# Attention masks of two transformer stacks: from a TensorE matmul per score bank to a ScalarE write, with a new order of steps and shared, once-cleared stack buffers

## The chip, the cores and the metric

The kernel runs on the 8 cores of one Trainium2 chip. Every core works on its own run of tokens, without talking to the others. The metric is the device time in microseconds of the slowest core. A core has a matmul engine (TensorE, PE in the rows), VectorE (DVE), ScalarE (ACT), GpSimd (POOL) and SyncE (SP), which here issues the DMAs. Each runs its own list of instructions in order; semaphores make one wait for another. Matmuls write PSUM, eight banks of 128 lanes x 512 fp32 numbers.

## The reference

Input x is (2, 1024, 128). The reference adds half of a deep network F to x, then a sliding-window attention, then half of the same F again, each on a layernormed x:

```python
x = x + 0.5 * F(layernorm(x))
x = x + window_attention(layernorm(x))     # 16 heads of 8, keys i-32 .. i
x = x + 0.5 * F(layernorm(x))

def F(x):                                  # the same weights both times
    for i in range(6):
        x = attn_layer(shift_tokens(x), Wqkv[i], q_scale[i], k_scale[i], Wo[i]) + x
        x = ffn_layer(shift_tokens(x), ln_g[i], ln_b[i], W1[i], b1[i], W2[i], b2[i]) + x
    return x
```

`attn_layer` projects to q, k and v of 16 heads of 64 numbers, divides q and k of each head by their norm, applies scales and a rotary turn, takes scores q.k * 8 in blocks of 32 queries against their own 32 keys and the 32 before, sets what lies outside the window to minus infinity, and takes a softmax, the weighted sum of v and a product with Wo. `ffn_layer` is layernorm, 128 to 2 x 341, a * gelu(gate), back to 128. `shift_tokens` moves the upper half of the features by one token.

## The kernel before

**Split.** Four cores share a row of 1024 tokens. Each computes the tokens it stores and, ahead of them, those that its layers look back on. The first network ("first stack", names f1_, shown as f_) works on 6, 5, 5, 5, 5 and 4 tiles of 128 tokens in its six layers, the second on 4, 3, 3, 3, 3 and 3. Tiles 1 and 3 are edge tiles: there a token before the row's start may lie, which is multiplied away by `keep` (L946, L999). The residual xT lies turned in SBUF, features in lanes.

**Phases.** Load of the input; `layernorm_to_columns` (L184) and first stack; `add_half_of_columns`; layernorm; `window_attention`; layernorm and second stack; half of it added; store. Each phase is a block: all engines meet at its end. The input's load and the layernorm are such blocks too. In the layernorm's block of each stack GpSimd clears five buffers of the stack (`clear`, L497): kT, x1T, v_tok and v_win, and a constant.

**A step.** Inside a stack the tiles of all layers form one list. The loop of each engine goes over steps i, and in one step works on parts of tile i (projection, norm, rotary turn), of tile i - 1 (scores, softmax, weighted values) and of tile i - 2 (Wo, residual, feed-forward). The order of the calls in these loops is written by hand, for each engine apart. Each part of q, k and v is done in two halves of 8 heads, 0 and 1. For tile i:
- TensorE projects a half of q, k or v into PSUM bank 0, 1 or 2 (L558). ScalarE squares q and k (L761, L768), VectorE multiplies them with cos and sin (L867, L869) and sums the squares (L891, L899). GpSimd adds the two products (L1043, L1049), takes the root in 12 small instructions (L114 to L136) and scales (L1061). The transposes `turn_q`, `turn_k` (L617, L626; QT0, QT1, KT0, KT1 in the table of tenants) turn the result, ScalarE copies it to qT and kT (L783, L793).
- ScalarE copies v to v_tok (L776), and SyncE moves it in five DMAs for each half to v_win, laid out by windows of keys (L522 to L525).
- `scores(i, g)` for half g writes bank 3 + g: first a matmul of an identity with the table pair_masks, 128x512 in bf16, which fills the bank with 0 or -1e30 (L570), then 16 small matmuls of 32 columns that add q.k to it (L579). VectorE takes the maximum (L906) and `lower` writes the scores less maximum to probs (L914), which frees the bank. ScalarE takes the exponential (L800), `turn_probs` turns the result (L635; PT0, PT1), ScalarE copies it (L806), and `times_v` makes the weighted values in three parts (L650; V0, V1, V2). VectorE divides by the sum (L925, L928), `turn_output` (L661; OT0, OT1) and a copy (L813) follow.
- Wo (L673), residual (L939, L940), turn (L683), layernorm with GpSimd's part `ln_root` (L1086, L1088), turn (L693), copy with scale (L824), up (L707), gelu (L834), gate (L983), down (L719) and residual (L994, L995).

Banks 5 to 7 are shared in turn by all the transposes, the weighted values and the feed-forward ("tenants"): `tenants_of_step` lists them in TensorE's order, and a tenant waits for the reader of the one three places before it. Exponential and gelu have different tables on ScalarE, so each step has two ACT_TABLE_LOADs. SyncE's queue has the moves of v in order of tiles, and between them the weights of the next layer, two buffers of each.

Of the kernel before, what the change touches and what calls it, by code (L numbers as in the profile page):

```python
# [22 lines left out]
P = 128  # L23
# [160 lines left out]
def layernorm_to_columns(nc, base, xT, ident, psum, name, first, scratch=None, sync=None, gpsimd=None, shifted=False, keep=None):  # L184


    with ExitStack() as ctx:  # L187
# [67 lines left out]
def add_half_of_columns(nc, base, xT, ident, psum, half_turned, half_added, before, first):  # L255


    with ExitStack() as ctx:
# [11 lines left out]
        def _(dve):  # L270
            for k, t in enumerate(tiles):
# [3 lines left out]
                dve.scalar_tensor_tensor(row, halves, 0.5, row, ALU.mult, ALU.add).then_inc(half_added, 1)  # L275


class Plan:
# [24 lines left out]
    def tenants_of_step(self, i):  # L303
# [15 lines left out]
            ("V2", i - 1),  # L319
            ("OT0", i - 1),  # L320
            ("QT0", i),
# [58 lines left out]
def stack(nc, dram, const, base, xT, psum, name, plan, load_constants=None, constants_loaded=None):  # L380
# [3 lines left out]
    with ctx:  # L384
# [3 lines left out]
        def sem(n):  # L388
            return ctx.enter_context(nc.semaphore(f"{name}_{n}"))
# [8 lines left out]
        x1T = sb("x1T", [P, WINDOW + COLUMNS + 1])  # L398
# [8 lines left out]
        kT = sb("kT", [P, PAIRS, 2, 2 * P])  # L407
        v_tok = sb("v_tok", [P, 2, 2, PAIRS * VALUES])
        v_win = sb("v_win", [P, 2, BLOCKS, 2, PAIRS * VALUES])
# [8 lines left out]
        lvare, rstd, minus_half = (sb(x, [P, 2]) for x in ("lvare", "rstd", "minus_half"))  # L418
# [9 lines left out]
        exp_done, pT_done, oT_done, xnT_done, gate_done = (sem(x) for x in ("exp_done", "pT_done", "oT_done", "xnT_done", "gate_done"))  # L428
# [6 lines left out]
        zeroed, tables_done, newton, q_added, k_added, q_normed, k_normed = (  # L435
            sem(x) for x in ("zeroed", "tables_done", "newton", "q_added", "k_added", "q_normed", "k_normed"))
# [1110 lines left out]
```

## Time and profile before

| | us |
|---|---|
| median of 3 runs | 1044.55 (1044.01 to 1063.2) |
| the profiled execution | 1044.8 |
| its span, first to last instruction, slowest core | 1043.0 |
| spans of the eight cores | 1034.9 to 1043.0 |

| engine | busy us | share |
|---|---|---|
| TensorE | 929.1 | 89% |
| GpSimd | 799.5 | 77% |
| VectorE | 779.0 | 75% |
| ScalarE | 677.5 | 65% |

The span has the first stack from about 24 to 590 us, the window attention from 598 to 648 and the second stack from 665 to 1040. In the stacks the granted clock of TensorE is 1.00 nearly throughout. Busy times of small instructions leave out the gaps between them (GpSimd's root has 11 such gaps), so a GpSimd at 87% of a stretch can be without a pause. The duration of a matmul in a row covers its way through the array, so that rows of TensorE overlap; the time that one costs is read from start to start.

### The profile page before, as it was taken

Reading aid. Unit: us, or ns where it says so; the run is one execution under the profiler, and the core shown is the slowest. Engines: PE = TensorE matmul, PEld = TensorE weight load, DVE = VectorE, ACT = ScalarE, POOL = GpSimd, SP = SyncE. Lnnn points to the kernel's source line nnn. Section 1 sums busy time; section 2 is a strip of 40 time slices with the busy share of each in tenths; the row PEclk is TensorE's granted clock in tenths of the full one; section 3 lists DMA queues with packets and bytes.
Section 4 is the critical chain, followed back from the end, with each engine's and each line's share of the span. In section 5 each row is a group of like instructions: output and inputs, shape, how many; then the busy total and the mean of one; then the engine's idle time right before and its main releaser. Section 6 shows DMA issues by size and latency. Waiting matters only on the chain. (4 is left out here: it accounts for less than half of the span.)

```text
span 1043.0 us, 29634 instructions; the slowest of 8 cores (1034.9 to 1043.0 us)
## 1 busy us (share of the span) xinstructions
PE 929.1 (89%) x10507; PEld 663.5 (64%) x10554; DVE 779.0 (75%) x1649; ACT 677.5 (65%) x1307; POOL 799.5 (77%) x1720
## 2 busy tenths in 40 slices
PE   1599999999999999799998497389999999999986
PEld 0267677677767766467776366157767777676764
DVE  6478888878888887678886444768887888888873
ACT  1366776767678676567867274258676777867773
POOL 5788888888888888788886041688888888888870
PEclk9999999999999999899999897699999999999997
DMA  4822241325424243132212000442143434333220
GB/s 121 228 63 64 60 130 47 105 60 129 104 51 118 66 104 108 42 104 54 68 48 62 1 1 27 157 108 62 50 129 104 128 105 123 104 113 99 68 63 8
DMA packets 59912, 88.28 MB, mean 85 GB/s; under 512 B 10876, under 2 KB 30584, under 8 KB 58232
## 3 DMA queue, kind: packets, MB, share of 16 engines
q1 hardware_dynamic: 59768, 86.39, 30.5%
q8 instruction: 87, 1.43, 0.6%
q14 instruction: 57, 0.47, 0.2%
HBM read 36.10 MB, written 0.20 MB: 35 GB/s over the span
## 5 line engine op out<-in xcount | busy, mean ns | idle before, releaser
L558 PE MATMUL psum<-f_w_qkv,xT 128*128 128x512 f32 x580 | 302.1, 619 | 7.0 <-PEq L187 3.3
L1061 POOL TENSOR_TENSOR f_qk<-f_straight,f_rnorm 128x512 f32<-128x512 f32 x192 | 197.7, 1051 | 0.2
L867 DVE TENSOR_TENSOR f_straight<-psum,f_turn_tables 128x512 f32<-128x512 f32 x192 | 131.3, 684 | 85.6 <-ACT f_squares L768 85.5
L793 ACT ACTIVATE f_kT<-psum 64x512 f32<-64x512 f32 x196 | 116.2, 593 | 84.1 <-PE psum L626 83.0
L813 ACT ACTIVATE f_oT<-psum 128x512 f32<-128x512 f32 x94 | 56.4, 601 | 145.5 <-PE psum L661 145.5
L869 DVE TENSOR_TENSOR f_crossed<-psum,f_turn_tables 128x512 f32<-128x512 f32 x192 | 130.6, 680 | 0.0
L1049 POOL TENSOR_TENSOR f_straight<-f_straight,f_crossed 128x512 f32<-128x512 f32 x98 | 124.8, 1273 | 5.2 <-DVE f_crossed L869 5.2
L558 PEld LDWEIGHTS psum<-f_w_qkv,xT 128*128 128x128 f32 x580 | 93.6, 194 | 50.7 <-issue 39.1
L1043 POOL TENSOR_TENSOR f_straight<-f_straight,f_crossed 128x512 f32<-128x512 f32 x94 | 119.9, 1276 | 0.0
L579 PE MATMUL psum<-f_kT,f_qT 128*32 128x128 f32 x3008 | 102.3, 277 | 8.6 <-ACT f_kT L793 1.3
L673 PEld LDWEIGHTS psum<-f_oT,f_w_o 128*128 128x128 f32 x752 | 90.8, 192 | 23.9 <-issue 21.8
L650 PE MATMUL psum<-f_v_win,f_pT 128*32 128x130 f32 x3008 | 102.7, 275 | 3.4 <-DVE xT L999 2.2
L579 PEld LDWEIGHTS psum<-f_kT,f_qT 128*32 128x32 f32 x3008 | 76.9, 110 | 27.7 <-issue 27.6
L673 PE MATMUL psum<-f_oT,f_w_o 128*128 128x128 f32 x752 | 91.9, 275 | 2.6 <-issue 2.6
L650 PEld LDWEIGHTS psum<-f_v_win,f_pT 128*32 128x32 f32 x3008 | 78.7, 108 | 22.7 <-issue 13.9
L906 DVE TENSOR_REDUCE f_neg_top<-psum 128x8 f32<-128x512 f32 x94 | 64.5, 686 | 29.9 <-PE psum L579 29.4
L928 DVE TENSOR_TENSOR f_o_tok<-psum,f_rtotal 128x384 f32<-128x384 f32 x141 | 72.4, 513 | 14.3
L707 PE MATMUL psum<-f_xnT,f_w 128*128 128x128 f32 (+1 forms) x564 | 76.2, 286 | 1.8 <-ACT f_xnT L824 1.8
L707 PEld LDWEIGHTS psum<-f_xnT,f_w 128*128 128x128 f32 (+1 forms) x564 | 65.6, 181 | 11.1 <-issue 11.1
L617 PEld LDWEIGHTS psum<-ident,f_qk 128*128 128x128 f32 x376 | 46.1, 143 | 39.8 <-issue 28.9
L626 PE MATMUL psum<-ident,f_qk 128*128 128x128 f32 x392 | 64.4, 288 | 7.8 <-POOL f_qk L1061 7.8
L768 ACT ACTIVATE f_squares<-psum 128x512 f32<-128x512 f32 x98 | 59.3, 605 | 15.5 <-PE psum L558 14.6
(136 smaller groups left out, 1889.4 us busy)
## 6 DMA issues: line engine op xcount, KB each, us to landing
f_v_win<-f_v_tok SPq DMA_DIRECT2D x282, 130.0 KB, 2.4
f_w_qkv<-in_Wqkv SPq DMA_DIRECT2D x12, 1024.0 KB, 7.4
f_v_win<-f_v_tok SPq DMA_DIRECT2D x188, 65.0 KB, 2.0
f_w_qkv<-in_Wqkv SPq DMA_DIRECT2D x12, 512.0 KB, 8.7
f_w_o<-in_Wo SPq DMA_DIRECT2D x12, 512.0 KB, 5.0
f_w<-in_W SPq DMA_DIRECT2D x12, 341.0 KB
f_qk_scales<-in_qk_scales SPq DMA_DIRECT2D x12, 128.0 KB, 3.6
f_w<-in_W SPq DMA_DIRECT2D x12, 128.0 KB
```

The source lines that it names most:

```text
L558: nc.tensor.matmul(psum[:, "qkv".index(what), :], xT[:, column(t):column(t) + P], w_qkv[:, l % 2, at:at + 512], start=True, stop=True).the ...
L579: last = nc.tensor.matmul(s_bank(g)[rows, at:at + P], qT[:, j, rows], keys, start=False, stop=True, skip_group_check=True, tile_position=( ...
L650: last = nc.tensor.matmul(bank[rows, at:at + 2 * VALUES], pT[:, j, rows], v_win[:, i % 2, b, :, j * VALUES:(j + 1) * VALUES], start=True, ...
L673: last = nc.tensor.matmul(bank[:, 0:size * P], w_o[:, l % 2, j, :], oT[:, j, 0:size * P], start=(j == 0), stop=(j == 7))
L707: last = nc.tensor.matmul(bank[0:m, part * 2 * P:part * 2 * P + wide], w_1[:, l % 2, at:at + m], xnT[:, 0:wide], start=True, stop=True, sk ...
L793: last = nc.scalar.activation(kT[r, 4 * half:4 * half + 4, h2, at:at + P], bank[r], ACT.Copy)
L867: dve.tensor_tensor(by_head(straight[:, c, :]), by_head(bank), cos.unsqueeze(1).broadcast_to([P, 8, DHEAD]), ALU.mult)
L869: return dve.tensor_tensor(halves(crossed[:, c, :]), halves(bank)[:, :, ::-1, :], sines, ALU.mult)
L928: dve.tensor_tensor(by_head(o_tok[:])[:, heads, :], bank[:, :, 0:DHEAD], spread(rtotal[:, heads], [P, 2 * (end - first), DHEAD]), ALU.mult ...
L1043: pool.tensor_tensor(straight[:, 2 * half, :], straight[:, 2 * half, :], crossed[:, 2 * half, :], ALU.add).then_inc(q_added, 1)
L1049: pool.tensor_tensor(straight[:, 2 * half + 1, :], straight[:, 2 * half + 1, :], crossed[:, 2 * half + 1, :], ALU.add).then_inc(k_added, 1)
L1061: return pool.tensor_tensor(by_head(qk[:, c, :]), by_head(straight[:, c, :]), spread(rnorm[:, at:at + 8], [P, 8, DHEAD]), ALU.mult)
```

## The change

- The mask is no matmul any more, except for the first tile with scores of each stack: ScalarE writes the table's part to the bank with a Copy (`mask(i, g)`, once `lower` of the tile before has read that bank), and the 16 small matmuls add to it. They wait for `masked` instead of `lowered`.
- The order of the calls changes on four engines. Much of it is where the loop begins: calls for tile i at the end of a step instead of calls for tile i - 1 at the start of the next. What really changes places is shown below.
- kT, x1T, v_tok, v_win and the constant are allocated once for both stacks. kT, x1T and the constant are cleared by GpSimd in the block of the input's load, v_win in two halves by ScalarE (there, and in the first layernorm's block, behind its squares), v_tok by GpSimd in the first layernorm's block. The second stack clears nothing.
- A semaphore that nobody waited for (`half_added`) is gone.

```diff
@@ layernorm_to_columns
                 nc.scalar.activation(square[:, g, :], centred[:, g, :], ACT.Square).then_inc(squared, 1)
+            if scalar:
+                scalar(act)
@@ Plan.tenants_of_step
             ("V2", i - 1),
+            ("QT0", i),
             ("OT0", i - 1),
-            ("QT0", i),
             ("OT1", i - 1),
@@ stack: scores
-                wait(pe, lowered, plan.of_half(i, g) - 2)
                 pe.wait_ge(qT_done, plan.of_half(i, g))
                 pe.wait_ge(kT_done, plan.of_key_half(i, g))
-                nc.tensor.matmul(s_bank(g), ident16[:], pair_masks[:, pair_mask_at(plan.tile[i], s)], start=True, stop=False, skip_group_check=True)
+                if plan.of_half(i, g) <= 2:
+                    nc.tensor.matmul(s_bank(g), ident16[:], pair_masks[:, pair_mask_at(plan.tile[i], s)], start=True, stop=False, skip_group_check=True)
+                else:
+                    pe.wait_ge(masked, plan.of_half(i, g) - 2)
@@ stack: ScalarE
+            def mask(i, g):
+                if not plan.whole(i) or plan.of_half(i, g) <= 2:
+                    return
+                act.wait_ge(lowered, plan.of_half(i, g) - 2)
+                nc.scalar.activation(s_bank(g), pair_masks[:, pair_mask_at(plan.tile[i], i % 2)], ACT.Copy).then_inc(masked, 1)
@@ stack: VectorE, the loop
-                rotate_k(i, 1)
                 top_of(i - 1, 1)
                 gated(i - 2, 0)
                 gated(i - 2, 1)
+                gated(i - 2, 2)
                 lower(i - 1, 1)
-                gated(i - 2, 2)
                 norm_k(i, 1)
+                rotate_k(i, 1)
@@ stack: GpSimd, the loop
...
-                add_k(i - 1, 0)
-                root(i - 1, 0)
-                add_k(i - 1, 1)
-                add_q(i - 1, 0)
-                scale_k(i - 1, 0)
+                add_k(i, 0)
+                root(i, 0)
+                add_q(i, 0)
+                scale_k(i, 0)
+                scale_q(i, 0)
+                add_k(i, 1)
+                root(i, 1)
@@ stack
-        def clear(pool):
-            pool.memset(minus_half[:], -0.5).then_inc(zeroed, 1)
-            pool.memset(kT[:], 0.0).then_inc(zeroed, 1)
-            pool.memset(x1T[:], 0.0).then_inc(zeroed, 1)
-            pool.memset(v_tok[:], 1.0).then_inc(zeroed, 1)
-            pool.memset(v_win[:], 0.0).then_inc(zeroed, 1)
@@ macaron: block of the input's load
+            @block.gpsimd
+            def _(pool):
+                pool.memset(kept["kT"][:], 0.0).then_inc(zeroed, 1)
+                pool.memset(kept["x1T"][:], 0.0).then_inc(zeroed, 1)
+                pool.memset(kept["minus_half"][:], -0.5).then_inc(zeroed, 1)
+
+            @block.scalar
+            def _(act):
+                act.wait_ge(cleared, 1)
+                act.activation(kept["v_win"][:, 0, :, :, :].rearrange("p b h x -> p (b h) x"), no_values, ACT.Copy)
@@ macaron
+        def clear_rest_of_v(act):
+            act.activation(kept["v_win"][:, 1, :, :, :].rearrange("p b h x -> p (b h) x"), no_values, ACT.Copy).then_inc(cleared, 1)
+            act.wait_ge(cleared, 2)
+
+        def ones_of_v(pool):
+            pool.memset(kept["v_tok"][:], 1.0).then_inc(zeroed, 1)
```

`no_values` is xT, cleared just before and not yet written, read as zeros; `cleared` counts 1 when VectorE has cleared it.

TensorE, before, from a step's scores of half 1 to the turned output. L558 is a projection, L635 the turned probabilities, L719 the feed-forward's way down, L650 the weighted values, L661 the turned output, L617 the turned q:

```order
L570 MATMUL psum<-pair_masks,ident 128x512
L579 MATMUL psum<-f_kT,f_qT 32x128 x16
L707 MATMUL psum<-f_xnT,f_w 128x128 x4
L707 MATMUL psum<-f_xnT,f_w 85x128 x2
L558 MATMUL psum<-f_w_qkv,xT 128x512 x2
L635 MATMUL psum<-ident,f_probs 128x128 x4
L719 MATMUL psum<-f_hidden,f_w 128x128 x3
L635 MATMUL psum<-ident,f_probs 128x128 x4
L650 MATMUL psum<-f_v_win,f_pT 32x130 x32
L558 MATMUL psum<-f_w_qkv,xT 128x512
L661 MATMUL psum<-ident,f_o_tok 128x128 x4
L617 MATMUL psum<-ident,f_qk 128x128 x4
```

TensorE, with the change, the same place (L550 projection, L629 turned probabilities, L713 way down, L644 weighted values, L611 turned q, L655 turned output):

```order
L573 MATMUL psum<-kT,f_qT 32x128 x16
L701 MATMUL psum<-f_xnT,f_w 128x128 x4
L701 MATMUL psum<-f_xnT,f_w 85x128 x2
L550 MATMUL psum<-f_w_qkv,xT 128x512
L629 MATMUL psum<-ident,f_probs 128x128 x4
L713 MATMUL psum<-f_hidden,f_w 128x128 x3
L629 MATMUL psum<-ident,f_probs 128x128 x4
L644 MATMUL psum<-v_win,f_pT 32x130 x12
L550 MATMUL psum<-f_w_qkv,xT 128x512
L644 MATMUL psum<-v_win,f_pT 32x130 x20
L611 MATMUL psum<-ident,f_qk 128x128 x4
L550 MATMUL psum<-f_w_qkv,xT 128x512
```

The mask matmul ahead of the scores is gone. Of the two projections behind the way up (q1 and v1) the second stands behind the first 12 matmuls of the weighted values. Turned q (QT0) stands ahead of the projection k0.

ScalarE, before, from the table load for gelu to the turned probabilities (L834 gelu, L776 copy of v0, L800 exponential, L806 copy of the turned probabilities, L761 square of q1):

```order
L834 ACT_TABLE_LOAD
L834 ACTIVATE f_gate<-psum,f_ffn_cols 128x128
L776 ACTIVATE f_v_tok<-psum 128x8x64
L834 ACTIVATE f_gate<-psum,f_ffn_cols 128x128
L834 ACTIVATE f_gate<-psum,f_ffn_cols 85x128
L800 ACT_TABLE_LOAD
L800 ACTIVATE f_probs<-f_probs 128x512
L806 ACTIVATE f_pT<-psum 128x512
L761 ACTIVATE f_squares<-psum 128x512
L806 ACTIVATE f_pT<-psum 128x512
```

ScalarE, with the change, the same place, and on to the masks (L835 gelu, L801 exponential, L807 copy of turned probabilities, L770 copy of v0, L755 square of q1, L777 copy of qT, L795 mask, L814 copy of turned output):

```order
L835 ACT_TABLE_LOAD
L835 ACTIVATE f_gate<-psum,f_ffn_cols 128x128 x2
L835 ACTIVATE f_gate<-psum,f_ffn_cols 85x128
L801 ACT_TABLE_LOAD
L801 ACTIVATE f_probs<-f_probs 128x512
L807 ACTIVATE f_pT<-psum 128x512
L770 ACTIVATE v_tok<-psum 128x8x64
L755 ACTIVATE f_squares<-psum 128x512
L807 ACTIVATE f_pT<-psum 128x512
L777 ACTIVATE f_qT<-psum 128x512
L795 ACTIVATE psum<-pair_masks 128x512
L814 ACTIVATE f_oT<-psum 128x4x128 x2
```

The copy of v0 stood between two gelus and stands behind the first copy of turned probabilities. Both table loads are where they were. A mask follows the copy of qT's half 0; the other follows the copy of kT's half 0.

## Rows read from the trace of the kernel before

**Rows 1.** Busy time of each engine in one stretch (start:end, length, then busy us).

```profile
120.00:160.00 40.00, 39.69 (x468) 28.92 (x460) 32.49 (x73) 28.08 (x51) 34.63 (x81) 1.00 0.34 98
```

**Rows 2.** Timeline of TensorE, one step: start, us, engine line op, operands, count.

```profile
311.43 0.66 PE L626 MATMUL psum<-ident,f_qk 128*128 128x128 f32 x4
...
314.52 0.38 PE L570 MATMUL psum<-pair_masks,ident 128*128 128x512 bf16 x1
...
314.83 1.08 PE L579 MATMUL psum<-f_kT,f_qT 128*32 128x128 f32 x32
...
317.27 1.88 PE L558 MATMUL psum<-f_w_qkv,xT 128*128 128x512 f32 x4
...
320.10 0.60 PE L635 MATMUL psum<-ident,f_probs 128*128 128x128 f32 x4
...
320.63 2.20 PE L650 MATMUL psum<-f_v_win,f_pT 128*32 128x130 f32 x64
...
322.76 1.12 PE L558 MATMUL psum<-f_w_qkv,xT 128*128 128x512 f32 x2
...
329.47 0.66 PE L626 MATMUL psum<-ident,f_qk 128*128 128x128 f32 x4
...
330.08 1.02 PE L558 MATMUL psum<-f_w_qkv,xT 128*128 128x512 f32 x2
```

**Rows 3.** Timeline of ScalarE, the same step; in brackets the idle time ahead.

```profile
312.12 1.20 ACT L793 ACTIVATE f_kT<-psum 64x512 f32<-64x512 f32 x2 [1.60 <-PE psum L626]
...
316.87 0.59 ACT L776 ACTIVATE f_v_tok<-psum 128x512 f32<-128x512 f32 x1
...
317.35 0.61 ACT L834 ACTIVATE f_gate<-psum,f_ffn_cols 128x128 f32<-128x128 f32 x2
...
317.98 1.28 ACT L800 ACT_TABLE_LOAD   x1
...
319.28 0.63 ACT L800 ACTIVATE f_probs<-f_probs 128x512 f32<-128x512 f32 x1
...
324.36 0.60 ACT L813 ACTIVATE f_oT<-psum 128x512 f32<-128x512 f32 x1 [2.99 <-PE psum L661]
```

**Rows 4.** Timeline, 410 to 413 us: ScalarE's exponential and the transposes behind it.

```profile
411.41 0.63 ACT L800 ACTIVATE f_probs<-f_probs 128x512 f32<-128x512 f32 x1
...
412.18 0.63 PE L635 MATMUL psum<-ident,f_probs 128*128 128x128 f32 x4 [0.24 <-ACT f_probs L800]
```

**Rows 5.** Timeline of GpSimd, its first instruction on the moments, three of 18 steps.

```profile
92.38 0.22 POOL L1086 TENSOR_SCALAR f_lvare<-f_moments 128x1 f32<-128x1 f32 x1 [0.24 <-DVE f_moments L963]
...
330.88 0.22 POOL L1086 TENSOR_SCALAR f_lvare<-f_moments 128x1 f32<-128x1 f32 x1 [0.23 <-DVE f_moments L963]
...
404.97 0.22 POOL L1086 TENSOR_SCALAR f_lvare<-f_moments 128x1 f32<-128x1 f32 x1 [0.97 <-DVE f_moments L963]
```

**Rows 6.** Timeline of VectorE and GpSimd at the entries of both stacks.

```profile
0.96 0.73 DVE L1419 MEMSET xT<- 128x801 f32 x1 [0.96 <-PEq L1539]
...
5.55 0.95 DVE L205 TENSOR_REDUCE f_in_mean<-base 128x6 f32<-128x768 f32 x1 [3.86 <-PEq L1408]
...
6.54 2.54 DVE L207 TENSOR_SCALAR f_in_mean<-f_in_mean 128x6 f32<-128x6 f32 x1
...
11.50 7.06 POOL L502 MEMSET f_v_win<- 128x8320 f32 x1
...
11.62 6.96 DVE L163 TENSOR_SCALAR f_in_rstd<-f_in_var 128x6 int32<-128x6 int32 x1
...
648.88 2.81 DVE L207 TENSOR_SCALAR f_in_mean<-f_in_mean 128x4 f32<-128x4 f32 x1
...
654.22 6.96 DVE L163 TENSOR_SCALAR f_in_rstd<-f_in_var 128x4 int32<-128x4 int32 x1
```

**Rows 7.** Timeline of VectorE, layernorm ahead of the window attention.

```profile
594.71 0.17 DVE L163 TENSOR_SCALAR ln_rstd<-ln_var 128x4 int32<-128x4 int32 x1
```

**Rows 8.** DMA issues, 640 to 670 us: count, size, median us to landing.

```profile
f_w_qkv<-in_Wqkv SPq DMA_DIRECT2D x2, 1024.0 KB, 7.5
```

More of the change, by code:

```diff
@@ L252, in layernorm_to_columns, with add_half_of_columns @@
             block.gpsimd(gpsimd)
-def add_half_of_columns(nc, base, xT, ident, psum, half_turned, half_added, before, first):
+def add_half_of_columns(nc, base, xT, ident, psum, half_turned, before, first):
     with ExitStack() as ctx:
@@ L274, in _ @@
                 halves = psum[:, k, 0:3 * P].rearrange("p (s d) -> p s d", s=2)[:, :, 0:64]
[L275 removed]
+                dve.scalar_tensor_tensor(row, halves, 0.5, row, ALU.mult, ALU.add)
 class Plan:
@@ L396, in stack @@
         qk_scales = sb("qk_scales", [P, 2, 4 * DHEAD])
-        x1T = sb("x1T", [P, WINDOW + COLUMNS + 1])
+        x1T, kT, v_tok, v_win, minus_half = (kept[x] for x in ("x1T", "kT", "v_tok", "v_win", "minus_half"))
         turn_tables = sb("turn_tables", [P, 2, 4 * DHEAD])
@@ L417, in stack @@
         stats, moments = sb("stats", [P, 2, 6]), sb("moments", [P, 2, 2])
-        lvare, rstd, minus_half = (sb(x, [P, 2]) for x in ("lvare", "rstd", "minus_half"))
+        lvare, rstd = sb("lvare", [P, 2]), sb("rstd", [P, 2])
         xn_tok = sb("xn_tok", [P, 2, P])
@@ L850, in _ @@
                 evac_p(i - 1, 0)
+                evac_v(i, 0)
                 square_q(i, 1)
                 evac_p(i - 1, 1)
+                evac_q(i, 0)
+                mask(i, 0)
                 evac_o(i - 1, 0)
-                evac_q(i, 0)
                 evac_o(i - 1, 1)
@@ L857, in _ @@
                 evac_k(i, 0)
+                mask(i, 1)
+                square_q(i + 1, 0)
+                evac_v(i, 1)
+                evac_k(i, 1)
+                square_k(i + 1, 1)
+                evac_q(i, 1)
+                exps(i, 0)
+                evac_ffn_columns(i - 1)
+                gelu(i - 1, 0)
+                gelu(i - 1, 1)
         @block.vector
@@ L1401, in macaron @@
         }
+        kept = {
+            "x1T": sb("x1T", [P, WINDOW + COLUMNS + 1]), "kT": sb("kT", [P, PAIRS, 2, 2 * P]),
+            "v_tok": sb("v_tok", [P, 2, 2, PAIRS * VALUES]), "v_win": sb("v_win", [P, 2, BLOCKS, 2, PAIRS * VALUES]),
+            "minus_half": sb("minus_half", [P, 2]),
+        }
         psum = ctx.enter_context(nc.psum_tensor("psum", [P, 8, 512], FP32))
-        x_arrived, tables_arrived, others_arrived, stored, cleared, half_turned, half_added = (
-            ctx.enter_context(nc.semaphore(n)) for n in ("x_arrived", "tables_arrived", "others_arrived", "stored", "cleared", "half_turned", "half_added"))
+        x_arrived, tables_arrived, others_arrived, stored, cleared, zeroed, half_turned = (
+            ctx.enter_context(nc.semaphore(n)) for n in ("x_arrived", "tables_arrived", "others_arrived", "stored", "cleared", "zeroed", "half_turned"))
+        no_values = xT[:, 0:PAIRS * VALUES].unsqueeze(1).broadcast_to([P, 2 * BLOCKS, PAIRS * VALUES])
         OTHERS = [n for n in const if n not in ("ident", "tables")]
@@ L1431, in constants_loaded @@
                 eng.wait_ge(others_arrived, 16 * len(OTHERS))
[L1433 to L1434 removed]
+        def clear_rest_of_v(act):
[3 more added lines that the diff above has]
+            pool.memset(kept["v_tok"][:], 1.0).then_inc(zeroed, 1)
+        stack(nc, dram, const, base, xT, psum, "f1", Plan("first"), kept, load_constants, constants_loaded, ones_of_v, clear_rest_of_v)
+        add_half_of_columns(nc, base, xT, const["ident"], psum, half_turned, 0, TILES - LAYER_TILES["attention"][0])
         layernorm_to_columns(nc, base, xT, const["ident"], psum, "ln2", TILES - LAYER_TILES["attention"][0])
         window_attention(nc, dram, const, base, xT, psum)
[L1437 to L1438 removed]
+        stack(nc, dram, const, base, xT, psum, "f2", Plan("second"), kept)
+        add_half_of_columns(nc, base, xT, const["ident"], psum, half_turned, LAYER_TILES["attention"][0], TILES - OUT_TILES)
         with ExitStack() as store:
```

47 lines of the change are left out of this document (14 added, 33 removed).

## The prediction, made before the changed kernel ran

> **What bounds the kernel now.** First the busy times of 40 us in the middle of the first stack [rows 1]: TensorE is busy 39.69 of 40 us at the full granted clock, GpSimd 34.63, VectorE 32.49, ScalarE 28.08. So within the stacks the step of a tile costs what TensorE needs for it. Then one step on TensorE in order of time [rows 2]. The transposes KT1 of one tile start at 311.43 and those of the next at 329.47: a plain step takes 18.04 us, and its rows show no wait. Third, ScalarE in the same step [rows 3]: it idles 2.99 us ahead of the copies of the turned output, so it is no bound by its sum. But from 312.12 to the end of the second exponential at 319.91 it works without a pause, two table loads in it, and TensorE's PT1 (the second turn of the probabilities) starts at 320.10, 0.19 us after that. Where PT1 does visibly wait for that exponential, it starts 0.14 us after its end (411.41 + 0.63 = 412.04, and 412.18) [rows 4]. So PT1 has some 0.05 us of slack, whatever ScalarE's average says. Fourth, GpSimd [rows 5]: its only wait in the plain step is 0.23 us for the moments, so its own floor is 18.04 - 0.23 = 17.8 us a step. Steps with an edge tile are longer: 17 steps lie between 92.38 and 404.97, 18.39 us each. Last, the entries of the stacks [rows 6]: TensorE idles there, and VectorE's layernorm sets the end. Its tiny L207 takes 2.54 and 2.81 us and L163 6.96 both times. The first L163 ends at 18.58, and GpSimd's memset of v_win at 11.50 + 7.06 = 18.56. In the layernorm ahead of the window attention, where GpSimd clears nothing, L163 takes 0.17 us [rows 7].
>
> **The masks.** 90 of 94 mask matmuls go. One starts at 314.52 and the scores behind it at 314.83 [rows 2]: 0.31 us. The other of a step has no row of its own and is priced as this one: 0.62 us of TensorE a step, all on the path. ScalarE gets 90 writes of 128x512. No such write is in the trace; nearest is its copy of 128x512: 0.48 us from start to start (316.87 to 317.35), 0.59 by its row [rows 3]. Two of them, 1.0 us (1.2 at most), stand behind the copies of half 0 of q and of k, where a pause of 2.99 and then one of 1.60 us lie [rows 3]. The bank of each was read by VectorE's lower of the tile before, most of a step earlier, and the scores come later than both. I cost them at nothing; without the pauses they would cost that 1.0 us, and below zero they can't be, as nothing is taken from ScalarE.
>
> **The new order.** The projection v1 moves from ahead of PT0 to behind the first part of the weighted values, V0. It is the same matmul pair, so its 0.86 us (1.88 for two projections, 1.02 for one [rows 2]) leaves the stretch from KT1 to PT1 and enters the one from PT1 to the next KT1. On ScalarE the copy of v0 leaves the busy stretch and goes behind the first copy of turned probabilities.
> - TensorE alone would now go from KT1 to PT1 in 8.67 (311.43 to 320.10) - 0.31 - 0.86 = 7.50 us.
> - ScalarE can't follow. From KT1's start to the end of the second exponential was 8.48 us; less the copy's 0.48 it is 8.00, and 0.14 later PT1 can start: 8.14. The rest is still in it: copies of kT and qT, a square, the first exponential, the normalised columns, table load, three gelus, table load, second exponential. So **PT1 waits 0.64 us in each step**; this is what is late next.
> - From PT1 to the next KT1 it was 9.37 us (320.10 to 329.47); now 9.37 - 0.31 + 0.86 = 9.92. The split of the weighted values puts two more changes between 32-column and full matmuls into it. A projection behind the weighted values has 1.12 us and another 1.02 [rows 2], so these cost 0 to 0.2 us.
>
> A plain step becomes 8.14 + 9.92 = 18.06 to 18.26 us, against 18.04: what the masks give turns into a wait. I take 18.16, +0.12; an edge step has the same two stretches and changes as much. For some 40 full steps that is +5 us, between +1 and +9. VectorE's lower of half 1 now stands behind the third gate too; it has from the last gelu's end (317.96) to the exponential's start (319.28) for these two: hidden, and if not, some tenths of a step. On GpSimd the scaling of half 0 comes ahead of an addition of half 1, the sum is the same. The copy of v0 comes 3 us later, and with it its five moves on SyncE's queue; V0 of that tile is a step away, and without that cover it would wait for the moves. No weight load is ahead of them that wasn't.
>
> **Clearing once.** Second stack: the five memsets go, so L207 falls from 2.81 and L163 from 6.96 to 0.17 each (L207 taken as L163): -9.4 us. The next cover is the load of weights: it lands 7.5 us after its issue at the block's start [rows 8], about when the layernorm would now be done, so at most some tenths come back. First stack: kT, x1T and the constant are cleared while the input arrives, v_win goes to ScalarE, and only v_tok's memset (2080 numbers a lane, 1.8 us at v_win's 7.06 for 8320) lies beside the layernorm. L163 gives 6.8. L207 starts 1.0 us into the block and would end with that memset, 0.8 us later, instead of after 2.54: -1.7. The half of v_win that ScalarE clears in that block (4160 numbers, 3.9 us at 0.48 us / 512) lies beside VectorE's root and ends about with the first transposes. The other half stands in the block of the input's load: VectorE's memset of xT ends at 1.69, a table load of 1.28 us fits beside it, and the copy ends at about 2.3 + 3.9 = 6.2, where the block ended at 5.5: +0.7. If that memset of xT had to wait for the one of kT (3.5 us by the same rate), as L207 did, it would be +3.7; the low end is 0, as the input comes only then. I take 0.7, since the reduction L205, the row nearest to it, starts with its block at 5.55, as kT's memset does by the code, and is not held up (0.95 us for 768 numbers). In sum -9.4 - 7.8 = -17.2, between -14 and -18.
>
> The Trainium skill (SBUF — State Buffer, section "Who interferes with whom") has VectorE and GpSimd share a port pair that one holds for a whole instruction, and says that a VectorE instruction with at most one SBUF input outside the two-port modes does not contend. By that rule the 0.7 stands and the 3.7 falls; L163 and L205 agree with it. The skill (ScalarE: Activation LUTs, section "What ACT_TABLE_LOAD costs") puts a table switch at 2.66 us, 1.38 of them a drain. In rows 3 the exponential starts 0.02 us after the load of 1.28 us, so the trace does not agree; by the page the load's block would end 1.4 us later than in my sum.
>
> **Sum**, against the profiled execution (span 1043.0, time 1044.8, so 1.8 us around it; the median of the runs is 1044.55, 0.25 lower): 1044.8 - 17.2 + 5 = 1032.6, **1033 us**. Fills and tails of the stacks are left at zero: there GpSimd's chain and single latencies set the pace, and neither changes.
>
> **Rivals.**
> - *PT1 does not wait, and GpSimd is the bound.* If ScalarE's stretch has more slack than the rows show, TensorE alone needs 18.04 - 0.62 = 17.4 and GpSimd holds the step at about 17.9. For it speak all sums of busy time, against it rows 2 to 4. From 18.39 to 17.9 in 40 steps is -20 us: 1044.8 - 17.2 - 20 = 1008 us; with half the wait left, about 1020.
> - *The entries give back less.* The weights land after the shorter layernorm, or xT's memset waits. At 3 us for each entry the time is 1039 us. For it: the first weights are asked for 0.7 us later while the tables are still under way. Against it: 7.5 us to landing, and the shorter layernorm needs about as much.
> - *Slower than before: the split costs.* V1 waits for its turned probabilities, which on ScalarE now stand behind the copy of v0, or a change of tile costs more than 0.1 us. From +0.43 us a step on (17.2 / 40) the kernel is slower than before; at +0.55 it is 1044.8 - 17.2 + 22 = 1050 us. Against it: the four ScalarE instructions end 0.48 x 3 + 0.6 - 0.1 = 1.95 us after the exponential, and V1 follows after 0.14 + 0.53 for PT1 (320.10 to 320.63), 0.8 for V0 (3/8 of 2.13) and 0.9 for v1, 2.4 us: not late, by 0.4.
>
> That masks stay where they were is no rival: the instruction rows of the change show four mask matmuls and 90 writes.
>
> **Chances.** My case 0.62, with a range of its own of 1027 to 1040; the first rival and its halfway cases 0.23 (1004 to 1024); less at the entries 0.1; the split 0.05. The range 1011 to 1042 leaves out the lower part of the first rival, the last one and a little of the third, under two in ten. A difference of 2% is about what a measurement of this kernel can tell from none; it lies at 1023.7. Faster by more: the first rival and a little of my case, 0.25. Slower by more: under half of the split, 0.02. Within: 0.73.
>
> **What would show it.** At the second entry L207 and L163 near 0.17 us and TensorE's first projection some 9.4 us sooner. In nearly every step a wait of some 0.6 us of the second transposes of f_probs for the exponential; steps of 18.1 to 18.3 us; ScalarE busy some 50 us more. Steps of 17.9 without a wait of GpSimd would prove the first rival, a wait of the weighted values for f_pT the last. The forecast falls above all if PT1's slack is more than the 0.05 us that I read.

## The result, and the profile of the changed kernel

The changed kernel takes 1034.36 us (median of 4 runs, 1033.41 to 1037.19); the kernel before took 1044.3 beside it. The ratio is 0.9909, with a 95% interval of 0.9885 to 0.9934: 10 us faster, less than 2%. The forecast was 1033 us. The profiled execution took 1034.55 us, its span is 1032.7, against 1044.8 and 1043.0 before. In some runs the cores of one die show a lower granted clock and take 15 us and more longer; every time here and below is the median of the other runs, of which e6, e10 and e11 have only one each and e9 two. Line numbers of the rows below are those of the changed kernel: L620 turns k (KT), L629 turns the probabilities (PT), L644 is the weighted values (V), L550 a projection, L611 the turn of q (QT), L573 the scores, L801 the exponential.

One plain step on TensorE (start, us, engine line op, operands, count; in brackets the idle time ahead and what ended it), in the same form as [rows 2]:

```profile
505.62 0.66 PE L620 MATMUL psum<-ident,f_qk 128*128 128x128 f32 x4
...
512.47 0.83 PE L713 MATMUL psum<-f_hidden,f_w 128*128 128x128 f32 x6
513.82 0.63 PE L629 MATMUL psum<-ident,f_probs 128*128 128x128 f32 x4 [0.52 <-ACT f_probs L801]
514.38 0.87 PE L644 MATMUL psum<-v_win,f_pT 128*32 128x130 f32 x24
515.18 1.12 PE L550 MATMUL psum<-f_w_qkv,xT 128*128 128x512 f32 x2
516.24 1.31 PE L644 MATMUL psum<-v_win,f_pT 128*32 128x130 f32 x40
517.48 0.66 PE L611 MATMUL psum<-ident,f_qk 128*128 128x128 f32 x4
...
522.89 1.08 PE L573 MATMUL psum<-kT,f_qT 128*32 128x128 f32 x32
523.90 0.66 PE L620 MATMUL psum<-ident,f_qk 128*128 128x128 f32 x4
```

From KT1 (505.62) to PT1 (513.82) are 8.20 us, and back to KT1 (523.90) 10.08: 18.28 us, against 8.67 + 9.37 = 18.04 in [rows 2]. PT1 now shows a wait, 0.52 us by its row. Counted from start to start it is 0.68: the feed-forward's way down ahead of it took 0.67 us before (this row of the trace of before, then PT1 at 320.10) and takes 1.35 now (512.47 to 513.82).

```profile
319.43 0.83 PE L719 MATMUL psum<-f_hidden,f_w 128*128 128x128 f32 x6
```

The page's row of PT1's line puts 26.8 us of the whole run on this wait (busy us, mean ns, then idle time ahead and what ended it):

```profile
L629 PE MATMUL psum<-ident,f_probs 128*128 128x128 f32 x376 | 57.9, 276 | 27.2 <-ACT f_probs L801 26.8
```

ScalarE in the same step, the counterpart of [rows 3]:

```profile
513.04 0.63 ACT L801 ACTIVATE f_probs<-f_probs 128x512 f32<-128x512 f32 x1
...
518.18 0.60 ACT L777 ACTIVATE f_qT<-psum 128x512 f32<-128x512 f32 x1 [2.56 <-PE psum L611]
518.67 0.60 ACT L795 ACTIVATE psum<-pair_masks 128x512 f32<-128x512 bf16 x1
...
522.03 0.58 ACT L795 ACTIVATE psum<-pair_masks 128x512 f32<-128x512 bf16 x1
```

The exponential ends at 513.67, and PT1 starts 0.15 us later. Both mask writes lie beside pauses: ScalarE idles 0.21 us behind the first of them and 0.87 a little behind the second. The steps are best compared by the start of GpSimd's first instruction on the moments, as in [rows 5]; these four stand for the pattern of a layer:

```profile
84.76 0.22 POOL L1089 TENSOR_SCALAR f_lvare<-f_moments 128x1 f32<-128x1 f32 x1 [0.78 <-DVE f_moments L966]
...
103.27 0.22 POOL L1089 TENSOR_SCALAR f_lvare<-f_moments 128x1 f32<-128x1 f32 x1 [0.65 <-DVE f_moments L966]
...
121.94 0.22 POOL L1089 TENSOR_SCALAR f_lvare<-f_moments 128x1 f32<-128x1 f32 x1 [0.80 <-DVE f_moments L966]
...
140.21 0.22 POOL L1089 TENSOR_SCALAR f_lvare<-f_moments 128x1 f32<-128x1 f32 x1 [0.47 <-DVE f_moments L966]
```

Steps of 18.51, 18.67 and 18.27 us; GpSimd waits in each, so it is no bound here. Before, the three were 18.53, 18.15 and 18.04. In the step that grew most TensorE's turn of q waits for VectorE's normalised output, 4.7 us in 16 such steps:

```profile
114.08 0.66 PE L611 MATMUL psum<-ident,f_qk 128*128 128x128 f32 x4 [0.29 <-DVE f_o_tok L931]
```

The entries are shorter. Second entry of before, then of the changed kernel (VectorE's reduction L205 that starts both, TensorE's first projection):

```profile
648.16 0.69 DVE L205 TENSOR_REDUCE f_in_mean<-base 128x4 f32<-128x512 f32 x1 [0.33 <-PEq L1115]
...
653.41 0.78 DVE L215 TENSOR_SCALAR f_in_var<-f_in_var 128x4 f32<-128x4 f32 x1
...
665.68 2.90 PE L558 MATMUL psum<-f_w_qkv,xT 128*128 128x512 f32 x3 [1.48 <-PEq L187]
```

```profile
644.90 0.69 DVE L205 TENSOR_REDUCE f_in_mean<-base 128x4 f32<-128x512 f32 x1 [0.33 <-PEq L1118]
...
645.62 0.17 DVE L207 TENSOR_SCALAR f_in_mean<-f_in_mean 128x4 f32<-128x4 f32 x1
...
647.52 0.17 DVE L215 TENSOR_SCALAR f_in_var<-f_in_var 128x4 f32<-128x4 f32 x1
647.72 0.17 DVE L163 TENSOR_SCALAR f_in_rstd<-f_in_var 128x4 int32<-128x4 int32 x1
...
652.39 3.68 PE L550 MATMUL psum<-f_w_qkv,xT 128*128 128x512 f32 x4 [1.48 <-PEq L187]
```

17.52 us became 7.49: 10.0 less. First entry, first projection of before and of the changed kernel:

```profile
23.88 2.04 PE L558 MATMUL psum<-f_w_qkv,xT 128*128 128x512 f32 x2 [1.85 <-PEq L187]
```

```profile
2.02 3.67 ACT L1435 ACTIVATE v_win<-xT 128x4160 f32<-128x4160 f32 x1
...
5.94 1.83 POOL L1458 MEMSET v_tok<- 128x2080 f32 x1 [0.97 <-POOLq L1417]
...
6.98 0.82 DVE L207 TENSOR_SCALAR f_in_mean<-f_in_mean 128x6 f32<-128x6 f32 x1
...
15.70 2.05 PE L550 MATMUL psum<-f_w_qkv,xT 128*128 128x512 f32 x2 [1.92 <-PEq L187]
```

8.2 less. So the entries gave 18.2 us, and 8 of them went again: 7.1 in the steps and 1.8 between the last step of the first stack and the first of the second, less 1.0 behind the last step. What the 1.8 us are was not traced; TensorE's granted clock differs from core to core there in both kernels (0.77 to 0.90 at the first stack's end), and the two profiles are of different cores.

### The profile page after: what moved, and what is told of

Read it like the earlier page. It is cut to its first block and busy times, and to the rows that moved or that the text cites. A ratio compares the mean times of both kernels' runs of the same rounds, so it can differ in the third digit from the quotient of the medians.

```text
span 1032.7 us, 29588 instructions; the slowest of 8 cores (1030.0 to 1032.7 us)
## 1 busy us (share of the span) xinstructions
PE 923.7 (89%) x10464; PEld 654.4 (63%) x10464; DVE 769.1 (74%) x1649; ACT 737.5 (71%) x1399; POOL 778.6 (75%) x1714
## 5 line engine op out<-in xcount | busy, mean ns | idle before, releaser
L550 PE MATMUL psum<-f_w_qkv,xT 128*128 128x512 f32 x580 | 312.2, 624 | 6.9 <-PEq L187 3.4
L787 ACT ACTIVATE kT<-psum 64x512 f32<-64x512 f32 x196 | 116.2, 593 | 51.7 <-PE psum L620 50.6
L777 ACT ACTIVATE f_qT<-psum 128x512 f32<-128x512 f32 x94 | 55.9, 595 | 133.7 <-PE psum L611 133.6
L550 PEld LDWEIGHTS psum<-f_w_qkv,xT 128*128 128x128 f32 x580 | 90.4, 195 | 29.3 <-issue 11.9
L644 PEld LDWEIGHTS psum<-v_win,f_pT 128*32 128x32 f32 x3008 | 77.3, 108 | 42.6 <-issue 20.7
L573 PE MATMUL psum<-kT,f_qT 128*32 128x128 f32 x3008 | 102.6, 278 | 0.2 <-ACT f_qT L777 0.2
L644 PE MATMUL psum<-v_win,f_pT 128*32 128x130 f32 x3008 | 102.8, 276 | 0.0
L573 PEld LDWEIGHTS psum<-kT,f_qT 128*32 128x32 f32 x3008 | 77.2, 110 | 15.2 <-issue 3.5
L629 PE MATMUL psum<-ident,f_probs 128*128 128x128 f32 x376 | 57.9, 276 | 27.2 <-ACT f_probs L801 26.8
L629 PEld LDWEIGHTS psum<-ident,f_probs 128*128 128x128 f32 x376 | 42.9, 141 | 58.7 <-issue 48.0
L611 PEld LDWEIGHTS psum<-ident,f_qk 128*128 128x128 f32 x376 | 43.6, 142 | 52.5 <-issue 33.2
L611 PE MATMUL psum<-ident,f_qk 128*128 128x128 f32 x376 | 60.0, 283 | 16.0 <-POOL f_qk L1064 11.3
```

The lines of the kernel that those rows point to most:

```text
L550: nc.tensor.matmul(psum[:, "qkv".index(what), :], xT[:, column(t):column(t) + P], w_qkv[:, l % 2, at:at + 512], start=True, stop=True).the ...
L573: last = nc.tensor.matmul(s_bank(g)[rows, at:at + P], qT[:, j, rows], keys, start=False, stop=True, skip_group_check=True, tile_position=( ...
L611: last = nc.tensor.transpose(bank[:, j * P:(j + 1) * P], qk[:, 2 * half, j * P:(j + 1) * P], ident[:])
L629: last = nc.tensor.transpose(bank[:, j * P:(j + 1) * P], probs[:, g, j * P:(j + 1) * P], ident[:])
L644: last = nc.tensor.matmul(bank[rows, at:at + 2 * VALUES], pT[:, j, rows], v_win[:, i % 2, b, :, j * VALUES:(j + 1) * VALUES], start=True, ...
L787: last = nc.scalar.activation(kT[r, 4 * half:4 * half + 4, h2, at:at + P], bank[r], ACT.Copy)
```

## The experiments

The kernel before took 1042.85 us beside e1 to e4 and 1043 us beside the others. By its ratio the changed kernel would take 1033.4 us there.

**First set: which part gives, which takes.** e1 takes back the move of the projection v1:

```
-                times_v(i - 1, 0)
-                project(i, "v", 1)
-                times_v(i - 1, 1)
+                project(i, "v", 1)       # ahead of turn_probs(i - 1, 0)
```

with ScalarE's copy of v0 between the gelus again.

> The change with one move undone: the projection v1 stands ahead of PT0 again and ScalarE's copy of v0 between the first two gelus; masks on ScalarE, QT0 ahead of k0, the once-cleared buffers stay. My theory (PT1 waits because ScalarE's stretch from KT1 to the second exponential is longer than TensorE's work there): the stretch is 8.48 + 0.15 = 8.63 us on ScalarE and 8.4 on TensorE, the wait falls from 0.5 to 0.2 us, PT1 to KT1 falls from 10.08 by the 0.86 of v1 and 0.2 of tile changes to 9.0; TensorE would need 17.65 and GpSimd holds the plain step at 17.8 to 17.9 instead of 18.27. 40 steps: 1016 to 1020 us. Rival (the wait comes from VectorE, whose lower of half 1 stands behind the third gate): the wait stays at 0.5 and the time at 1030 or more. Rival 2 (masks themselves hold ScalarE up): also no gain.

Measured 1031.75 us, ratio 0.9893 [0.9878, 0.9908]: 2 us less than the change, which the intervals don't part, and not 15; the expectation missed. The stretch KT1 to PT1 is 8.63 us as expected, since the copy of v0 is back in ScalarE's busy stretch; by starts PT1 still waits 0.26 us, behind 0.67 for the way down. The return was expected at 9.0 and is 9.42, so the plain step is 18.05 us and not 17.8. TensorE's list of waits in e1 (us in total, times, longest) shows two that were not in the sum, both for VectorE, whose rotation of k's second half stands late in the new order:

```profile
PE psum L644 <- DVE xT L1002: 12.4, 16, 0.8
PE psum L611 <- DVE f_o_tok L931: 9.7, 41, 0.3
```

L644 is the second part of the weighted values: its bank is that of the way down, so it waits for the residual behind it, which in 16 steps ends with an edge tile's product with `keep` (L1002). L611 is the turn of q. In the changed kernel the projection v1 stands between the first and the second part and covers the first of these waits.

e2 has all orders of before, with the mask writes on ScalarE behind the copies of half 0 of q and k.

> The whole order of before on all engines (QT0 between the turned outputs, VectorE's and GpSimd's order too), masks on ScalarE behind the copies of half 0, once-cleared buffers. My theory: masks save 0.5 us of TensorE a step and GpSimd's floor of 17.8 lets 0.2 to 0.4 of it through: 1015 to 1021 us. If the moves of QT0 and GpSimd's scalings in the new order are worth something by themselves, it is some us slower than the first run. Rival (masks on ScalarE gain nothing): as the run with the old order and mask matmuls, 1027.

e3 has all new orders, with the masks as matmuls.

```
-                if plan.of_half(i, g) <= 2:
+                wait(pe, lowered, plan.of_half(i, g) - 2)
+                if True:
                     nc.tensor.matmul(s_bank(g), ident16[:], pair_masks[...], start=True, ...)
-                else:
-                    pe.wait_ge(masked, plan.of_half(i, g) - 2)
```

> The change's order and once-cleared buffers, but all masks as matmuls of TensorE. My theory: of the two matmuls the one ahead of the scores of half 1 fits into the wait of PT1 (0.68 us today), only the other costs, 0.2 to 0.3 us a step: 1034.4 + 8 to 12 = 1042 to 1046 us, with PT1's wait down to 0.3. Rival (masks worth their full 0.6 us a step in any order): 1058.

e4 is the kernel before with the shared, once cleared buffers alone.

> Only the once-cleared shared buffers on the kernel before: old order, mask matmuls. My theory (entries give 17 us, all the rest of the change costs about 6): 1044.4 - 8.2 - 10 = 1026 to 1028 us, so faster than the whole change by 6 to 8 us. Rival (the entries give less and the masks give the rest): 1034 or more.

The four corners, in us:

| | masks on TensorE | masks on ScalarE |
|---|---|---|
| orders of before | e4: 1023.6 | e2: 1024.7 |
| new orders | e3: 1046.8 | the change: 1033.4 |

e4, ratio 0.9812 [0.9798, 0.9827], gained 19 us where 16 to 18 were expected, and is 10 us faster than the whole change; e2, ratio 0.9823 [0.9807, 0.984], missed its 1015 to 1021. The new orders cost 23 us with the masks on TensorE and 9 with them on ScalarE (e3: ratio 1.0038 [1.0023, 1.0053], just above the expected 1042 to 1046). e3 waits at PT1 as the change does, which is not what was expected:

```profile
513.09 0.66 PE L619 MATMUL psum<-ident,f_qk 128*128 128x128 f32 x4
...
516.14 0.39 PE L563 MATMUL psum<-pair_masks,ident 128*128 128x512 bf16 x1
516.46 1.08 PE L572 MATMUL psum<-kT,f_qT 128*32 128x128 f32 x32
...
521.55 0.63 PE L628 MATMUL psum<-ident,f_probs 128*128 128x128 f32 x4 [0.52 <-ACT f_probs L800]
```

KT1 to PT1 is 8.46 us there, 0.26 more than with the masks on ScalarE. ScalarE's three gelus take 1.20 us in it against 0.93, since TensorE's way up stands behind the masked scores. So the stretch is not ScalarE's alone, and this mask is worth 0.26 us although PT1 waits. A plain step of e3 is 18.76 us against e4's 18.06: the new orders cost 0.70 us, and the masks on ScalarE give back 0.49.

In the old order the masks gave nothing. e2's plain step is 18.10, e4's 18.06. The mask of half 1 lies in the stretch KT1 to PT1, which is 8.63 us in e2 against 8.67 before: ScalarE's way to the second exponential sets it, as the prediction had it. The rows show what became of the mask of half 0 (e2, timelines of ScalarE, then of TensorE):

```profile
512.84 0.60 ACT L814 ACTIVATE f_oT<-psum 128x512 f32<-128x512 f32 x1 [2.99 <-PE psum L655]
...
513.81 0.61 ACT L795 ACTIVATE psum<-pair_masks 128x512 f32<-128x512 bf16 x1
514.33 0.60 ACT L814 ACTIVATE f_oT<-psum 128x512 f32<-128x512 f32 x1
```

```profile
513.98 1.02 PE L550 MATMUL psum<-f_w_qkv,xT 128*128 128x512 f32 x2
515.03 2.02 PE L667 MATMUL psum<-f_oT,f_w_o 128*128 128x128 f32 x16
```

The mask stands in the queue ahead of the second copy of the turned output, which ends at 514.93; the Wo product waits for it and starts at 515.03, 1.05 us after the projection ahead of it, which takes 0.86 when nothing waits.

**Second set: which order costs, and can the masks give.** e5 is e2 with the new orders of VectorE and GpSimd alone.

> The kernel of e2 (old orders of steps, masks on ScalarE, buffers cleared once) with the new orders of VectorE and GpSimd alone; TensorE, ScalarE and the order of the banks' tenants stay old. e2 took 1024.7 us and the whole change is worth 1032.8 us on that chip (0.9909 of 1042.9... 1033), so 8 us of the change's new orders are unexplained. Theory A: they come from where the turn of q stands (ahead of the turn of the output, and with it q's evacuation ahead of the output's, and its tenant place), not from VectorE and GpSimd: 1023 to 1027 us, steps beside edge tiles at 18.5 as in e2. Theory B: they come from VectorE's and GpSimd's orders (rotate of k's second half three places later, its two additions four places later): 1029 to 1033 us, with steps of 18.67 us beside the edge tiles.

Measured 1040.5 us, ratio 0.9977 [0.9965, 0.9989]: 16 us lost, more than theory B had. Steps of 18.28, 18.91 and 18.51 us, in e2 18.10, 18.15 and 18.51. Most of the loss is in the middle kind, where the second part of the weighted values waits as in e1, 12.1 us in 16 steps:

```profile
114.13 1.32 PE L644 MATMUL psum<-v_win,f_pT 128*32 128x130 f32 x40 [0.77 <-DVE xT L1002]
```

VectorE's timeline in a plain step of e5:

```profile
515.89 0.35 DVE L986 SCALAR_TENSOR_TENSOR f_hidden<-psum,f_ffn_cols,f_gate 128x128 f32<-128x128 f32 x1 [0.47 <-ACT f_gate L835]
516.63 0.60 DVE L986 SCALAR_TENSOR_TENSOR f_hidden<-psum,f_ffn_cols,f_gate 128x128 f32<-128x128 f32 x2 [0.39 <-ACT f_gate L835]
517.16 0.68 DVE L917 TENSOR_TENSOR f_probs<-psum,f_neg_top 128x512 f32<-128x512 f32 x1
517.76 0.67 DVE L902 TENSOR_REDUCE f_norm<-f_squares 128x8 f32<-128x512 f32 x1
518.35 0.68 DVE L870 TENSOR_TENSOR f_straight<-psum,f_turn_tables 128x512 f32<-128x512 f32 x1
...
521.30 0.56 DVE L931 TENSOR_TENSOR f_o_tok<-psum,f_rtotal 128x384 f32<-128x384 f32 x1
```

The rotation of k's second half, 1.2 us, stood ahead of the gates, where it filled the time that VectorE would else wait for ScalarE's gelus. Moved behind them, it leaves 0.86 us of waits for the gelus, and then lies ahead of the residual and of the normalising of the output. In an edge step the weighted values wait for the residual, as above; in a plain one the turn of the output starts 1.13 us after the projection ahead of it, against 0.96 in e2. VectorE's new order also puts the lower of half 1 behind the third gate. That was not run alone, but the second exponential starts right behind its table load all the same (516.86 + 1.28, and 518.16).

e6 puts both mask writes into ScalarE's pause, in the kernel of e2:

```
                 evac_p(i - 1, 1)
+                mask(i, 0)
+                mask(i, 1)
                 evac_o(i - 1, 0)
```

> The kernel of e2 with both mask writes moved into ScalarE's pause of 2.99 us behind the second evacuation of the turned probabilities (1.2 us fit there). Theory A (in e2 the masks gain nothing because the one of half 0 stands ahead of the second evacuation of the output, so that the Wo product starts 1.05 us after the projection instead of right behind the other evacuation): PT1 to KT1 falls from 9.46 to about 9.0 us, KT1 to PT1 stays 8.63, GpSimd at 17.82 us a step is the bound: plain step 17.85 to 17.95, 1015 to 1020 us. Theory B (TensorE's masks were hidden anyway, the step hangs on GpSimd or on ScalarE's table loads): 18.05 a step as in e2 and e4, 1023 to 1025 us.

Measured 1013.2 us (one run), with a plain step of 17.90. The Wo product starts 0.86 us after the projection again (e6, core 0):

```profile
508.45 1.02 PE L550 MATMUL psum<-f_w_qkv,xT 128*128 128x512 f32 x2
509.31 1.95 PE L667 MATMUL psum<-f_oT,f_w_o 128*128 128x128 f32 x16
```

GpSimd's first instruction on the moments, same core:

```profile
495.92 0.22 POOL L1089 TENSOR_SCALAR f_lvare<-f_moments 128x1 f32<-128x1 f32 x1
...
513.82 0.22 POOL L1089 TENSOR_SCALAR f_lvare<-f_moments 128x1 f32<-128x1 f32 x1
```

No wait stands ahead of it: GpSimd is the bound. Most steps of 18.51 fell to 17.96 too, which gave more than the plain ones did; why they fell so far was not traced. e11 is the same kernel again.

> The kernel of e6 once more, for a ratio of its own: its trace had a plain step of 17.90 us and steps beside edge tiles of 17.96 us, without a wait on GpSimd, and one undisturbed run of 1013.2 us. Theory A: 1011 to 1015 us. If the single run was a stray: 1020 us or more.

Measured 1015.3 us (one run), so neither has an interval; the eight cores have spans of 1007 to 1014 us in these two runs, against 1036 to 1043 before. This version beats both kernels: some 29 us faster than the one before, 19 than the change.

e7 replaces the gelu by the identity in the changed kernel, so both table loads go and the output differs.

> The changed kernel with the gelu replaced by the identity (left out: the gelu of the feed-forward, so the output differs), so that ScalarE loads no table in the steps: 2 x 1.28 us out of its stretch from the turned k to the second half's exponentials. Theory A (this stretch is what the turned probabilities wait for, and behind it GpSimd is the bound): the wait of 0.68 us a step at the turn of the probabilities goes, a plain step takes 17.8 to 17.9 us, 1006 to 1014 us. Theory B (the whole new order is limited elsewhere, by VectorE's chain or by the edge tiles): 18.2 us or more a step, 1025 to 1032 us.

Measured 1030.2 us, ratio 0.9873 [0.9853, 0.9892]. Theory B held in time; plain steps are 17.97, the others 18.52 and 18.68 as in the change. Without 2.56 us of table loads the gelus wait 1.00 us for TensorE's way up, the second exponential 1.01 us for VectorE's lower, which stands behind the three gates, and PT1 still waits 0.22 us for the exponential. So behind the table loads the chain of way up, gelus, gates and lower is nearly as long.

e8 lets the second stack clear its buffers again.

> The changed kernel in which the second stack clears its five buffers again on GpSimd at its start, as before the change (first stack untouched). Theory A (the two LayerNorm statistics of the second entry were blocked by GpSimd's large clears): L163 and L207 of the second entry go back to 6.96 and 2.81 us, the first projection comes 9 to 10 us later, 1041 to 1043 us on a chip where the changed kernel takes 1032.8 us. Theory B (a part of it was the new buffers' place or the new end of the stage ahead): 1035 to 1038 us.

Measured 1044.4 us, ratio 1.0009 [0.9998, 1.002]: 10.4 us more than the change (1.0009 - 0.9909 = 0.0100 of 1043), 1 us above theory A's range. At its second entry L207 takes 2.81, L215 0.77 and L163 6.96 us, as before:

```profile
645.83 2.81 DVE L207 TENSOR_SCALAR f_in_mean<-f_in_mean 128x4 f32<-128x4 f32 x1
...
651.17 6.96 DVE L163 TENSOR_SCALAR f_in_rstd<-f_in_var 128x4 int32<-128x4 int32 x1
```

**Third set: the square of orders, and the bound of e6.**

> The changed kernel with VectorE's and GpSimd's orders of before; TensorE's, ScalarE's and the tenants' orders stay new. With e2 (all old, 1024.7 us), e5 (VectorE and GpSimd new, 1040.8 us on a chip where before took 1044.1 us) and the change (all new, 1034.4 us) it closes a square of four. Theory A (the return stretch of TensorE, PT1 to KT1, is what sets a plain step, 8.20 + 10.08 us, and VectorE's late rotation of the second k only adds the 0.29 us wait at the turn of q beside edge tiles): plain step 18.2 to 18.3, steps beside edge tiles down from 18.67 to about 18.3 to 18.5, 1027 to 1033 us. Theory B (the new TensorE order needs GpSimd's early q of half 0, since the turn of q now stands before the turn of the output): the old GpSimd order gives that q 1.28 us later, TensorE waits for it at the turn of q, steps of 18.8 us and more, 1038 to 1050 us.

Measured 1028.1 us (two runs), theory A. Plain steps are 18.31, those beside edge tiles 18.30 instead of 18.67. That closes the square, all with the masks on ScalarE, in us:

| | VectorE, GpSimd as before | VectorE, GpSimd new |
|---|---|---|
| TensorE, ScalarE as before | e2: 1024.7 | e5: 1040.5 |
| TensorE, ScalarE new | e9: 1028.1 | the change: 1033.4 |

So the new orders of TensorE and ScalarE cost 3 us alone and give 7 beside VectorE's new one, as v1 then covers the wait of the weighted values.

> The kernel of e2 with GpSimd's new order alone (the addition for the second half of k moved behind the scaling of q's first half). e5, which had VectorE's new order too, cost 16 us over e2. Theory A (VectorE's late rotation of the second half of k is what costs: it puts 1.28 us of work between the second half's score operations and the normalising of the output, for which the turn of the output waits): GpSimd's order alone costs nothing, 1023 to 1027 us. Theory B (the second half's k gets ready too late on GpSimd for its turn): 1033 to 1041 us, the turn of the second k waits for the scaling on GpSimd.

Measured 1024.9 us (one run), theory A: GpSimd's order costs nothing, steps of 18.05, 17.99 and 18.52. So the 16 us of e5 belong to VectorE's order, alone or together with GpSimd's; VectorE's alone wasn't run.

> The kernel of e6 with the product of rotation tables and scales (128x256, 0.72 us on GpSimd in every step) moved to VectorE, into its pause of 1.34 us ahead of the first rotation of k. Theory A (in e6 GpSimd alone is the bound, 17.90 us of work a step with no wait): GpSimd's work is 17.17 us, next stands the loop of TensorE and ScalarE, 8.63 us from the turned second k to the second turn of the probabilities and about 9.05 us back, 17.7 us a step, 1002 to 1007 us. Theory B (that loop, 8.63 + 9.27 = 17.90 us, was as much a bound): 17.85 to 17.9 us a step, 1011 to 1013 us. Theory C (the product slows GpSimd's work beside it, or delays the chain on VectorE): 1014 us or more.

Measured 1018.3 us, 3 to 5 more than e6. The 0.72 us left GpSimd, which now waits 0.65 us in a plain step:

```profile
512.80 0.43 DVE L1014 TENSOR_TENSOR f_turn_tables<-tables,f_qk_scales 128x256 f32<-128x256 f32 x1
...
518.43 0.22 POOL L1092 TENSOR_SCALAR f_lvare<-f_moments 128x1 f32<-128x1 f32 x1 [0.65 <-DVE f_moments L966]
```

The plain step fell from 17.90 to 17.83 only, 8.63 from KT1 to PT1 and 9.20 back: the loop of TensorE and ScalarE stood right behind GpSimd (theory B's reason). The steps where VectorE multiplies an edge tile's residual by `keep` became longer, 18.57 instead of 17.96, and the turn of that residual on TensorE now waits for it, by up to 0.42 us in 14 steps (theory C's).

## Why the prediction was right, and where its steps were off

- *The masks.* 0.31 us each was read from the one of half 1, which gave 0.30 on TensorE (the turned layernorm at 508.50, the scores at 508.73, 0.23; before 0.53). That of half 0 gave 0.21 (Wo product to scores 1.88, before 2.09), so the term of 0.62 was 0.51. ScalarE's writes cost nothing, as said: 0.60 us by their rows, in pauses.
- *PT1 waits.* This mechanism held. Predicted 0.64 us and a stretch of 8.14 us; measured 0.68 and 8.20. It follows from ScalarE's stretch, as worked out, but e3 adds that TensorE's way up is in that stretch too, by 0.26 us.
- *The return.* Predicted 9.92 and 0 to 0.2 for two tile changes; measured 10.08, the split at 514.38, 515.18 and 516.24 with 1.06 for the projection within it. A plain step grew by 0.24 rather than 0.12, within the range of +0.02 to +0.22 but for 0.02.
- *An edge step changes as much as a plain one.* This step failed. Of three kinds of step, 18.04 grew by 0.24, 18.15 by 0.52, and 18.53 not at all. The middle kind is VectorE's: with the old orders of VectorE and GpSimd (e9) it is 18.30, and GpSimd's alone costs nothing (e10). In it VectorE has the late rotation and then the product with `keep`, and the turn of q waits 0.29 us for the normalised output behind them. The prediction counted VectorE's lower behind the third gate as hidden and did not cost the late rotation. The mean came out near, +0.13 us a step over 17 steps of the first stack, where before had two odd steps of 19.13 and 18.85; with 18.15 in their place it would be +0.22.
- *Clearing once.* -9.4 at the second entry was 10.0 (e8: 10.4); L207 and L163 give 9.4 of it, and the other 0.6 is L215, which took 0.78 beside the memset of v_tok and takes 0.17 now; the prediction had left it out. -7.8 at the first was 8.2: the layernorm there starts 0.4 us later and not 0.7, and L215 gives 0.2. L207 ended with v_tok's memset (6.98 + 0.82 = 7.80, the memset 5.94 + 1.83 = 7.77), and xT's memset was not held by kT's: VectorE's runs from 0.96 for 0.73 us while GpSimd's runs from 0.72 for 3.51. The Trainium skill (SBUF — State Buffer, "Who interferes with whom") says that a VectorE instruction with at most one SBUF input outside the two-port modes does not contend with GpSimd, and these two rows agree. The Trainium skill (ScalarE: Activation LUTs, "What ACT_TABLE_LOAD costs") adds a drain of 1.38 us to a table switch, and the trace does not agree: the load ahead of the exponential ends at 513.03, and the exponential starts at 513.04.
- *The first rival.* Without a wait at PT1, GpSimd at 17.9 us a step: e1 shows that putting v1 back doesn't reach it, since VectorE's waits come up, e6 that the masks can, with the old orders. Its price, 1008 us, was close to e6's 1013 to 1015.
- The sum was right within 2 us, since two misses offset each other: the entries gave 1 us more, and the steps and the tail took 3 more than +5.

That the masks' gain went into the wait at PT1 is right as an account of the rows, but short of the cause. It is the new orders that cost 0.70 us a plain step with the masks on TensorE, and 23 us in all; the masks on ScalarE give back 13 of them, and in the old orders, placed in the pause, 8 to 10. Two things in the new orders cost, by the runs with the masks on ScalarE: v1 leaves a stretch that ScalarE sets for one that TensorE fills (18.31 us a plain step in e9 against 18.10 in e2, and 18.27 in the change against 18.05 in e1), and VectorE's late rotation holds up the edge steps (e5).

## What to carry to other kernels

An instruction that is taken off the bounding engine gives only what the engines that stand within some tenths of a microsecond leave; measure each part of a change alone before judging them together, since here one part gave 19 us and the others together took 10 of them. In an in-order queue the place of an added instruction matters more than its length: the same two mask writes gave nothing ahead of a copy that the next product waits for, and 8 to 10 us in a pause. And work that is moved to where its engine has to wait for another (the rotation behind the gates) can be paid twice, as the rows of e5 show it: once as a pause and once as delay of what stood behind it, here the residual and the normalised output.

## What the runs showed of the hardware

- ScalarE's copy with 4160 numbers a lane took 3.67 us, 0.88 ns each, less than the 0.94 estimated; its write of a bf16 mask of 128x512 into PSUM 0.58 to 0.61 us, as the copies of fp32 do.
- The same product of 128x256 took 0.72 us on GpSimd (e6) and 0.43 on VectorE (e12).
- Two instructions of 128x4 on VectorE took 2.81 and 6.96 us beside GpSimd's memsets (e8) and 0.17 each without them (the change); a third, L215, 0.77 and 0.17.
- Splitting the weighted values around a projection cost 0.11 us: 0.80 + 1.06 + 1.24 from 514.38 to 517.48, against 2.13 and 0.86 by [rows 2].
